# First attention of an eight-stage block: constant operand rows written once in SBUF, band tables one step sooner

**Trace summary.** The page is one execution under the profiler, slowest core; times in us unless marked ns, Lnnn a source line. Parts: engine busy times, 40 slices in busy tenths (PEclk is TensorE's granted clock), DMA queues, the critical chain, the costliest instruction groups (busy, mean ns, idle before and its releaser), DMA issues. The chain is left out here.

```text
span 3158.5 us, 60245 instructions
## 1 busy us (share of the span) xinstructions
PE 2455.4 (78%) x20734; PEld 1552.3 (49%) x20734; DVE 2087.4 (66%) x3493; ACT 1548.1 (49%) x2590; POOL 890.9 (28%) x1311
## 2 busy tenths in 40 slices
PE   3699999999767777758679678647888888866667
PEld 1466676666535545537547437422332333334454
DVE  4688888888786576568696396456566556644554
ACT  1466666666444344338554254223444444443443
POOL 1443434343262153100070170112222222221220
PEclk7799999999888898879899898876777777878889
DMA  8566666666220011000120120041111111100000
GB/s 201 133 145 143 147 144 144 149 143 148 55 70 15 14 45 25 14 4 1 32 53 6 26 53 5 14 176 37 41 40 40 40 34 37 40 15 5 12 8 21
DMA packets 248665, 195.74 MB, mean 62 GB/s; under 512 B 60884, under 2 KB 213993, under 8 KB 246473
## 3 DMA queue, kind: packets, MB, share of 16 engines
q1 hardware_dynamic: 247976, 192.70, 24.5%
q10 hardware_dynamic: 544, 1.08, 0.3%
HBM read 112.69 MB, written 62.01 MB: 55 GB/s over the span
## 5 line engine op out<-in xcount | busy, mean ns | idle before, releaser
L2338 ACT ACTIVATE dh_probT<-dh_tt 128x1024 f32<-128x1024 f32 x288 | 291.5, 1028 | 369.2 <-PE dh_tt L2110 369.2
L772 DVE TENSOR_REDUCE ah_negmax<-ah_scores 128x1 f32<-128x1024 f32 x256 | 313.5, 1225 | 8.8
L2271 DVE TENSOR_REDUCE dh_tile_max<-dh_sa 128x8 f32<-128x1024 f32 x192 | 234.7, 1222 | 110.9 <-PE dh_sa L2075 110.5
L817 ACT ACTIVATE ah_prob<-ah_scores,ah_negmax 128x1024 f32<-128x1024 f32 x256 | 284.6, 1112 | 18.5 <-DVE ah_negmax L772 13.8
L669 PE MATMUL ah_turned<-ident_s,ah_prob 128*128 128x128 f32 x2048 | 273.9, 277 | 8.1 <-DVE ah_probT L757 7.6
L801 ACT ACTIVATE ah_probT<-ah_turned 128x512 f32<-128x512 f32 x256 | 153.7, 600 | 220.9 <-PE ah_turned L669 220.9
L847 POOL TENSOR_TENSOR ah_far<-ah_masks,ah_raw 128x512 f32<-128x512 f32 x128 | 134.3, 1049 | 404.4 <-ACT ah_raw L807 399.5
L669 PEld LDWEIGHTS ah_turned<-ident_s,ah_prob 128*128 128x128 f32 x2048 | 232.4, 146 | 23.0 <-issue 16.4
L2139 PE MATMUL dh_outp<-dh_probT,dh_v 128*32 128x512 f32 (+3 forms) x1536 | 236.8, 661 | 3.3 <-ACT dh_outT L2343 2.5
L757 DVE COPY ah_probT<-ah_turned 128x512 f32<-128x512 f32 x256 | 175.4, 685 | 30.1 <-PE ah_turned L669 30.0
L2271 DVE TENSOR_REDUCE dh_tile_max<-dh_sb 128x4 f32<-128x512 f32 x192 | 132.0, 688 | 91.9 <-PE dh_sb L2075 91.9
(11 more groups left out here) (500 smaller groups left out, 6022.1 us busy)
## 6 DMA issues: line engine op xcount, KB each, us to landing
aa_win<-ah_band SPq DMA_DIRECT2D x128, 256.0 KB, 4.2
ah_pwin<-aa_win SPq DMA_DIRECT2D x128, 192.0 KB, 3.3
ah_cwin<-aa_win SPq DMA_DIRECT2D x128, 192.0 KB, 3.6
ffn0a_v_prev<-ffn0a_v_own SPq DMA_DIRECT2D x14, 520.0 KB, 4.6
ffn1a_v_prev<-ffn1a_v_own SPq DMA_DIRECT2D x14, 520.0 KB, 4.4
dh_q_s<-df_qh SPq DMA_DIRECT2D x64, 96.0 KB
dh_k_s<-df_kh SPq DMA_DIRECT2D x64, 96.0 KB
dh_q_t<-df_qh SPq DMA_DIRECT2D x64, 96.0 KB, 2.4
```

Source lines behind the costliest of these rows:

```text
L772: dve.tensor_reduce(negmax[:, s % 2:s % 2 + 1], row, AX.X, ALU.max, negate=True).then_inc(max_ready, 1)
L817: act.activation(prob[:, s % 2, :], scores[:, s % 2, :, :].rearrange("p b c -> p (b c)"), ACT.Exp, bias=negmax[:, s % 2:s % 2 + 1], accum_ ...
L2271: dve.tensor_reduce(dst, src, AX.X, ALU.max).then_inc(s_max, 1)
L2338: act.activation(probT[:, j], tt[:, (TS * par + j) % 2], ACT.Exp).then_inc(exp_done, 1)
```

**Old kernel.**

| What | Value |
|---|---|
| median of 3 runs | 3176.82 us |
| profiled execution, own time | 3160.18 us |
| its span | 3158.5 us |
| span of the heads stage (first score matmul 108.25, last window addition 830.5) | 722 us |
| window 67 to 86 us: PE, DVE, ACT, POOL busy; DMA share | 0, 0, 0, 0 us of 19; 0.77 |
| window 300 to 450 us: PE, DVE, ACT, POOL busy; DMA share | 139.6, 128.7, 103.1, 60.7 us of 150; 0.62 |
| TensorE clock granted, 45 to 120 us / 150 to 750 us | 0.50 / 1.00 |
| whole execution: PE, DVE, ACT, POOL busy | 78%, 66%, 49%, 28% |

**Task.**

```python
q, k, v = split_heads(h @ Wq + bq), split_heads(h @ Wk + bk), split_heads(h @ Wv + bv)
scores = einsum('bhqd,bhkd->bhqk', q, k) / scale
pos_k = (rel_embeddings @ Wk + bk)                      # 64 positions
c2p = take_along_axis(einsum('bhqd,hpd->bhqp', q, pos_k), clip(rel + 32, 0, 63))
p2c = take_along_axis(einsum('bhkd,hpd->bhkp', k, pos_k), clip(-rel + 32, 0, 63))
scores = scores + (c2p + swapaxes(p2c, -1, -2)) / scale
probs = softmax(scores)
out = einsum('bhqk,bhkd->bhqd', probs, v) @ Wo + bo + hidden_states   # then a layer norm
```

**Patch.** The 18 far rows are made up of 6 rows of data that change with the head, and 12 of ones or zeros. The operand tiles move from the heads stage to the outer stage. GpSimd sets them to zero in the prepare stage and nine small DMAs put the ones in; the 26 stores of constants to DRAM, half of them issued by ScalarE, are gone, as are the 12 stores of a compact copy (kxf). The load of each head then brings 6 far rows for each operand in place of 9 or 18; the one of kx now reads with a stride instead of from the compact copy. The number of load DMAs of a head stays 9. In the heads stage the band of tile pair 0 of head g+2 is made at step 7 of head g, and pairs 1 to 3 of head g+1 at steps 0 to 2 rather than 1 to 3.

```diff
-        def store_constants(eng, b):
-            eng.wait_ge(filled, 3)
-            gs = slice(b * HEADS, (b + 1) * HEADS)
-            eng.dma_start(qf[gs, 6:9, :], ones[:]).then_inc(constants, 16)
-            for half in range(2):
-                r = half * FARROWS
-                for sign in range(2):
-                    for rows, src in ((slice(r, r + 3), (ones, zeros)[sign]), (slice(r + 3, r + 6), (zeros, ones)[sign])):
-                        eng.dma_start(kf[sign, gs, rows, :], src[:]).then_inc(constants, 16)
-                        if sign != half:
-                            eng.dma_start(kxf[gs, rows, :], src[:, :, 0:SEQ // 2]).then_inc(constants, 16)
+        def set_ones(sp):
+            n = 0
+            sp.wait_ge(cleared, len(ops))
+            one = ones[0:3, 0:2, 0:SEQ // 2].rearrange("r a (t c) -> r a t c", t=QT)
             for half in range(2):
+                r = STACK + 3 * half
+                for par in range(2):
+                    dst = ops["q"][r:r + 3, par, :].rearrange("r (t h c) -> r t h c", t=QT, h=2)[:, :, half, :]
+                    sp.dma_start(dst, one[:, par]).then_inc(stored, 16)
+                    n += 1
+            for name, at in (("kp", (6, 12)), ("km", (9, 15))):
+                for r in at:
+                    sp.dma_start(ops[name][STACK + r:STACK + r + 3], ones[0:3, 0:2, :]).then_inc(stored, 16)
+                    n += 1
+            sp.dma_start(ops["kx"][STACK + 9:STACK + 15].rearrange("r a t c -> r a (t c)"),
+                         ones[0:6, 0:2, 0:SEQ // 2]).then_inc(stored, 16)
+            return n + 1
...
                 ln.norm.gpsimd(pool)
+                for operand in ops.values():
+                    pool.memset(operand[:], 0.0).then_inc(cleared, 1)
...
-                        for half in range(2):
-                            rows = slice(half * FARROWS + 6, half * FARROWS + 9)
-                            sp.dma_start(kf[sign, gs, rows, :], far_k).then_inc(stored, 16)
-                        own = slice((1 - sign) * FARROWS + 6, (1 - sign) * FARROWS + 9)
-                        for part in range(3):
-                            sp.dma_start(kxf[gs, own][:, part].rearrange("g (t c) -> g t c", t=QT),
-                                         far_k[:, part].rearrange("g (t h c) -> g t h c", t=QT, h=2)[:, :, 0, :]).then_inc(stored, 16)
-                        n += 6
-                sp.wait_ge(constants, 16 * 13 * BATCH)
+                        for kind, r in ((sign, 0), (sign, 3), (2, 3 - 3 * sign)):
+                            sp.dma_start(kf[kind, gs, r:r + 3, :], far_k).then_inc(stored, 16)
+                        n += 4
                 sp.wait_ge(stored, 16 * n)
...
                 for c in range(NCH):
                     ln.keep(act, c)
-                store_constants(act, 0)
                 act.wait_ge(evac, 8)
...
-                    far = slice(STACK, KROWS)
-                    upper, lower = slice(STACK, STACK + FARROWS), slice(STACK + FARROWS, KROWS)
+                    far, upper, lower = (slice(STACK + r, STACK + r + 6) for r in (0, 6, 12))
...
-                                     (kx_s[far, par].rearrange("r t c -> r (t c)"), kxf[g])):
+                                     (kx_s[far, par], halves(kf[2, g])[:, :, 0, :])):
...
-                sp.wait_ge(ops_clear, 3)
                 load_band(0, 0)
...
-                sp.wait_ge(ops_clear, 4)
                 load_head(0, 0)
...
-                        if more and t < PAIRS:
-                            if t == 0:
-                                pe.wait_ge(band_ops[1 - par], 48 * (i + 1 + par))
-                            pe.wait_ge(band_raw, PAIRS * (2 * i + par + 1) + t)
-                            band_tiles(t, 1 - par)
+                        if more and t < PAIRS - 1:
+                            pe.wait_ge(band_raw, PAIRS * (2 * i + par + 1) + t + 1)
+                            band_tiles(t + 1, 1 - par)
+                        if not last and t == QT - 1:
+                            pe.wait_ge(band_ops[par], 48 * (i + 2))
+                            pe.wait_ge(band_raw, PAIRS * (2 * i + par + 2))
+                            band_tiles(0, par)
...
-                for operand in (tb_s, qb_s, kb_s, q_s):
-                    dve.memset(operand[:], 0.0).then_inc(ops_clear, 1)
...
-                        if t < PAIRS and not (last and par == 1):
-                            keep_band(t, PAIRS * (2 * i + par + 1) + t + 1)
+                        if t < PAIRS - 1 and not (last and par == 1):
+                            keep_band(t + 1, PAIRS * (2 * i + par + 1) + t + 2)
+                        if t == QT - 1 and not last:
+                            keep_band(0, PAIRS * (2 * i + par + 2) + 1)
...
                         if not (last and par == 1):
-                            pool.wait_ge(win_stored, 64 * (2 * i + par + 1))
-                            for pair in range(PAIRS):
-                                finish_band(pair, PAIRS * (2 * i + par + 1) + pair + 1)
+                            for pair in range(1, PAIRS):
+                                if pair == PAIRS // 2:
+                                    pool.wait_ge(win_stored, 64 * g1)
+                                finish_band(pair, PAIRS * g1 + pair + 1)
+                        if not last:
+                            pool.wait_ge(win_stored, 64 * g1 + 32)
+                            finish_band(0, PAIRS * (g1 + 1) + 1)
```

More of the change, by code:

```diff
@@ L243, in attn_a @@
         qh = st.dram("qh", (G, STACK, SEQ), BF16)
-        qf = st.dram("qf", (G, FARROWS, SEQ), BF16)
+        qf = st.dram("qf", (G, 6, SEQ), BF16)
         kh = st.dram("kh", (G, STACK, SEQ), BF16)
-        kf = st.dram("kf", (2, G, 2 * FARROWS, SEQ), BF16)
-        kxf = st.dram("kxf", (G, 2 * FARROWS, SEQ // 2), BF16)
+        kf = st.dram("kf", (3, G, 6, SEQ), BF16)
         tab = st.dram("tab", (G, STACK, 2 * P), BF16)
@@ L251, in attn_a, with attn_a_prepare @@
         win = st.dram("win", (2, 2, QT, SKEW))
-        attn_a_prepare(nc, x, d, cst, xn, vh, qh, qf, kh, kf, kxf, tab, win, inv_scale)
-        attn_a_heads(nc, cst, ctx, vh, qh, qf, kh, kf, kxf, tab, win)
+        ops = {n: st.sb(n, [KROWS, 2, SEQ], BF16) for n in ("q", "kp", "km", "qb", "kb")}
+        ops["kx"] = st.sb("kx", [KROWS, 2, QT, 64], BF16)
+        ops["tb"] = st.sb("tb", [KROWS, 2, 2 * P], BF16)
+        attn_a_prepare(nc, x, d, cst, xn, vh, qh, qf, kh, kf, tab, win, ops, inv_scale)
+        attn_a_heads(nc, cst, ctx, vh, qh, qf, kh, kf, tab, win, ops)
         attn_a_finish(nc, x, d, cst, xn, ctx)
-def attn_a_prepare(nc, x, d, cst, xn, vh, qh, qf, kh, kf, kxf, tab, win, inv_scale):
+def attn_a_prepare(nc, x, d, cst, xn, vh, qh, qf, kh, kf, tab, win, ops, inv_scale):
     ident = cst["ident"]
@@ L279, in attn_a_prepare @@
         ones = st.sb("ones", [HEADS, 3, SEQ], BF16)
-        zeros = st.sb("zeros", [HEADS, 3, SEQ], BF16)
         zwin = st.sb("zwin", [P, 2056])
@@ L295, in attn_a_prepare @@
         fsplit, fhigh, fmid = st.sem("fsplit"), st.sem("fhigh"), st.sem("fmid")
-        stored, constants = st.sem("stored"), st.sem("constants")
-        def store_constants(eng, b):
-            eng.wait_ge(filled, 3)
-            gs = slice(b * HEADS, (b + 1) * HEADS)
-            eng.dma_start(qf[gs, 6:9, :], ones[:]).then_inc(constants, 16)
-            for half in range(2):
-                r = half * FARROWS
-                for sign in range(2):
-                    for rows, src in ((slice(r, r + 3), (ones, zeros)[sign]), (slice(r + 3, r + 6), (zeros, ones)[sign])):
-                        eng.dma_start(kf[sign, gs, rows, :], src[:]).then_inc(constants, 16)
-                        if sign != half:
-                            eng.dma_start(kxf[gs, rows, :], src[:, :, 0:SEQ // 2]).then_inc(constants, 16)
+        stored, cleared = st.sem("stored"), st.sem("cleared")
+        def set_ones(sp):
+            n = 0
+            sp.wait_ge(cleared, len(ops))
+            one = ones[0:3, 0:2, 0:SEQ // 2].rearrange("r a (t c) -> r a t c", t=QT)
+            for half in range(2):
+                r = STACK + 3 * half
[10 more added lines that the diff above has]
+            return n + 1
         def load(sp):
@@ L321, in load @@
             sp.dma_start(head_of[:], d["head_of"]).then_inc(loaded, 16)
-            sp.wait_ge(filled, 3)
+            sp.wait_ge(filled, 2)
             for slot in range(2):
@@ L327, in load @@
                     sp.dma_start(flat, zwin[:, 0:QT * 257].rearrange("p (t c) -> p t c", t=QT)).then_inc(stored, 16)
-            store_constants(sp, 1)
         def fill(pool):
@@ L331, in fill @@
             pool.memset(ones[:], 1.0).then_inc(filled, 1)
-            pool.memset(zeros[:], 0.0).then_inc(filled, 1)
         ln = NormTurn(nc, st, x, xn, xT, 1e-5, ident, banks[:, 6:8, :])
@@ L344, in _ @@
                 load(sp)
-                n = 4
+                n = 4 + set_ones(sp)
                 sp.wait_ge(t_done, 4)
```

(22 more changed lines are left out.)

**Outcome.** The kernel needs nearly the same time, 0.21% more.

The change makes the kernel slightly slower: a median of 3182.68 us over 20 runs (3175.99 to 3187.34) against 3175.10 us over 20 runs of the kernel before (3166.75 to 3185.06), ratio 1.0021 with a 95% interval of 1.0014 to 1.0028, so about 7 us.

A forecast was written before the change was run, and what follows sets the result against it. The prediction took store issue to bound the prepare stage and SyncE's serial loop the heads stage; 17 us before the heads plus about 9 us over 31 loops made 26 us, giving 3151 us, range 3133 to 3165.

The forecast's parts named there:

- SyncE's serial loop sets the period, and the sooner band buys nothing by itself: Heads stage: SyncE's loop sets the 22.6 us period, hardly waits for the band (1.7 us in all), shortens only by issue.
- Two q far loads of six rows should cost a third less than of nine, -0.6 us: Heads stage, SyncE's queue: both loads took 1.91 us for nine rows each; six rows save 0.6 us per loop.
- The kx far load becomes strided, +0.3 us: Heads stage, SyncE's queue: the load, 0.28 us from the compact copy, costs 0.3 us more per loop when strided.
- -0.3 us per head: Heads stage: net issue change of q and kx far loads, 31 times, about 9 us gained.
- The prepare stage gives 15 us and the start of the heads stage 2: Split of q and k about 9 us sooner, fewer stores 6 us, heads loads not waiting for VectorE's clears 2 us.
- the 17 of the forecast: Before the first head: sum of the gains in the prepare stage and at the heads stage's start, 17 us.
- fall in time that is idle: Prepare stage: GpSimd's clears and the nine small DMAs were to fall in idle time.
- The rival of the prediction: Heads stage: strided issue does not fall with rows, kx rises to 0.95 us; +0.67 us per loop, 21 us, about 3181 us.

**Why the prediction was wrong.**

**The main cause.** The kernel is 7 us slower because one small load became slow to issue, and the queue that issues it sets the pace of the stage. The last load of each head, the far rows of kx, takes 0.79 us on SyncE's queue when it reads every second block of 64 columns of six rows, and took 0.28 us when it read 18 whole rows of a compact copy. SyncE works through one serial loop per head (issue twelve operand loads, store half a window, wait for it to land, read it back, twice), and that loop sets the pace of PE. With the other loads it makes the issue 7.61 instead of 7.16 us per head, 31 heads times 0.45 is 14 us lost, against 9 us won ahead of the first head, where the 26 stores of constants and the 12 of the compact copy are gone. With the same six rows read without the stride (a kernel that leaves out the picking of every second block), the load took 0.27 us to issue and the kernel 3165.5 us, 0.9969 of the kernel before; with the strided load issued twice it took 3209.7 us, 1.0096.

**SyncE's serial loop sets the period, and the sooner band buys nothing by itself: right.** The prediction held that the queue of SyncE, not PE, sets the time of a head. With the band put back to its old steps the period of a head stayed at 23.50 us (23.49 in the changed kernel) and SyncE waited 0.3 us for it in 670 us. With the sooner band alone added to the kernel before, the ratio was 0.9988 (0.9975 to 1.0002). What was added to the issue of a head, or taken from it, came back in the period: 0.89 us added by issuing the load twice, 0.94 measured; 0.47 taken away with the stride, 0.46 measured. PE's busy share of 93% (139.6 of 150 us) did not argue against it, since PE could only do a head's work once its window had come. The Trainium skill, page "Perfetto Trace Analysis", section "What 'DMA-bound' means", says that a kernel may be bound on the issuing sequencer, when its track is solid DMA slices. By that rule one would have passed this queue over: it waits 223 of 670 us. It binds nonetheless, since its waits and its issue are in series.

**Two q far loads of six rows should cost a third less than of nine, -0.6 us: wrong, and the step that failed most.** Medians over the stage: 837 ns for nine rows, 792 ns for six, 0.09 us saved per head for both. The prediction took the issue time as proportional to rows, with no row at hand of the same pattern in two sizes. That missed by 0.51 us per head, 16 us of the kernel. What stood in the trace should have warned it: the strided load of 48 rows of kx takes 0.62 us, less than the strided one of nine rows.

**The kx far load becomes strided, +0.3 us: right in sign, short by 0.2.** It went from 0.28 to 0.79 us. Together with the q loads the forecast was -0.3 us per head; measured is +0.45, which also has 0.06 us more for the kp far load (0.39 to 0.45). That is a miss of 0.75 us times 31, 23 us, and it turns the sign of the whole.

**The prepare stage gives 15 us and the start of the heads stage 2: right in sign, too large.** Forecast were 9 us from a sooner split of q and k, 6 from fewer stores of far terms, and 2 from loads that no longer wait for VectorE's clears. From profile to profile, the split started 6.6 us sooner (34.09 against 40.64). From there to the end of the last store's issue it was 39.8 instead of 42.9 us, 3.1 won. The stage closed 4.4 us behind that store instead of 2.6, 1.8 lost, so that it ended 7.9 us sooner (GpSimd's first operation of the next stage moved from 86.16 to 78.23 us). The loads then began 0.4 us behind the close instead of 2.6, the 2 us that were forecast, and took 10.6 instead of 9.4 us up to the first window store, 1.3 lost. Together the first window store came 8.8 us sooner, for the 17 of the forecast.

The stores were mis-sized in what replaces them. The twelve stores of the compact copy did take 9.0 us of issue, but the other stores of far terms, sixteen now and twelve before, took 13.2 us instead of 7.5; the four of q's far terms alone, unchanged in number, took 4.0 instead of 2.5. The forecast had 2 us for this. Why they issue more slowly was not looked into.

The split lost 2.5 us of its 9 because GpSimd's clears were to "fall in time that is idle". GpSimd was idle, but VectorE was not. The clears on GpSimd and the operations on VectorE beside them, after:

```profile
19.36 1.96 DVE L432 TENSOR_SCALAR ap_far_w<-ap_head_of,ap_table 128x16 f32<-128x16 f32 x4
19.44 1.79 POOL L348 MEMSET aa_km<- 66x2048 bf16 x1
19.91 1.53 DVE L435 CAST ap_tparts<-ap_table 128x256 bf16<-128x256 f32 x1
21.19 2.00 POOL L348 MEMSET aa_qb<- 66x2048 bf16 x1
21.48 0.43 DVE L437 TENSOR_TENSOR ap_trest<-ap_table,ap_tparts 128x256 f32<-128x256 f32 x1
21.94 1.39 DVE L439 CAST ap_tparts<-ap_trest 128x256 bf16<-128x256 f32 x1
...
33.30 0.75 DVE L447 TENSOR_SCALAR ap_val<-ap_banks,ap_bk 128x512 f32<-128x512 f32 x1 [0.36 <-PE ap_banks L397]
```

The same operations before:

```profile
21.88 0.65 DVE L431 TENSOR_SCALAR ap_far_w<-ap_head_of,ap_table 128x16 f32<-128x16 f32 x4
22.43 0.29 DVE L434 CAST ap_tparts<-ap_table 128x256 bf16<-128x256 f32 x1
23.22 0.29 DVE L438 CAST ap_tparts<-ap_trest 128x256 bf16<-128x256 f32 x1
...
30.84 0.75 DVE L446 TENSOR_SCALAR ap_val<-ap_banks,ap_bk 128x512 f32<-128x512 f32 x1
```

And with the band at its old steps, which has the same prepare stage as the changed kernel:

```profile
20.22 6.03 DVE L435 CAST ap_tparts<-ap_table 128x256 bf16<-128x256 f32 x1
...
25.52 0.52 POOL L348 MEMSET aa_tb<- 66x512 bf16 x1
```

The first cast takes 0.29 us in both profiles without the clears, and 0.66, 1.18, 1.53 and 6.03 us in the four with them; in each of the four it ends 0.2 us after one of the clears ends (at 21.23 us in the changed kernel; in the rows just above behind the last clear, at 26.04). From the first of these operations to VectorE's first evacuation of the projection it is 4.35 us (19.36 to 23.71) instead of 2.01 (21.88 to 23.89), 2.3 us lost. The rows overlap, so their durations do not add up. No run left out the clears; this is read from six profiles.

PE, whose first two matmuls of 512 columns (two records each) are done at 20.71 us, then stands for 3.90 us until VectorE has emptied a bank. PE's matmuls behind that wait, and the windows 19:23, 23:27 and 27:31 us (length, busy time of PE, PEld, DVE, ACT, POOL, granted clock, DMA share, GB/s), after:

```profile
24.61 2.05 PE L397 MATMUL ap_banks<-ap_xT,ap_Wq 128*128 128x512 f32 x2 [3.90 <-DVE ap_val L445]
...
28.15 1.92 PE L397 MATMUL ap_banks<-ap_xT,ap_Wq 128*128 128x512 f32 x2
```
```profile
19.00:23.00 4.00, 1.71 (x4) 0.40 (x3) 3.90 (x9) 0.00 (x0) 4.00 (x3) 1.00 1.09 298
23.00:27.00 4.00, 2.40 (x3) 1.18 (x4) 2.39 (x5) 0.00 (x0) 3.44 (x4) 0.61 1.10 294
27.00:31.00 4.00, 4.00 (x6) 1.28 (x5) 1.94 (x3) 0.00 (x0) 0.00 (x0) 0.54 0.27 68
```

Two of the matmuls before, the first of the eight and a later one:

```profile
21.24 2.07 PE L396 MATMUL ap_banks<-ap_xT,ap_Wq 128*128 128x512 f32 x2
...
25.71 1.02 PE L396 MATMUL ap_banks<-ap_xT,ap_Wk 128*128 128x512 f32 x2
```

The granted clock went from 1.00 (2.4 GHz) to 0.50 (1.2 GHz) after that idle time, and stayed there from 24 to 30 us, while four matmuls took 1.4 to 2.1 us each (1.0 to 1.1 before, the first two left out); before it was 1.00 in all three windows. Slow matmuls were there before too, though: the first two took 2.07 and 1.58 us at a granted clock that reads 1.00, where the first two after took 1.12 and 1.02, and the traces do not say why. From the first evacuation to the end of the last it is 10.3 us instead of 7.7, 2.6 us lost. So the last evacuation ends at 34.05 us instead of 31.59, 2.5 us later, though VectorE had come to its small operations 2.5 us sooner (19.36 against 21.88).

The clock does not fall in every execution. It fell to 0.50 in the three profiles in which PE stood for 3.5, 3.9 and 7.3 us at this place, and stayed at 1.00 with the kx far load unstrided, where the same prepare stage let PE stand for 1.4 us. There the first window addition came at 97.7 us; with the band at its old steps, the 7.3 us, it came at 103.5 us, and in the changed kernel at 100.9. The Trainium skill, page "SBUF — State Buffer", section "SBUF: two separate sides", states that VectorE and GpSimd share a pair of ports as an exclusive lock, held for a whole instruction, and that a VectorE operation contends for it in a two-port mode or, with two inputs in SBUF, against a GpSimd operation that reads SBUF. The trace agrees: the casts end just behind the clears, and the subtraction of two tensors, beside a clear, which reads nothing, kept its 0.43 us (0.42 before). That the casts ran in a two-port mode, no run shows. At the other end of the stage, the DMA engines still had a share of 0.57 from 74.0 us, when SyncE's last store had been issued (73.88), to the close at 78.2. That the queues drained there is read from the trace; no run took it apart.

**The sum.** Forecast -17 - 9 = -26 us. Measured -9 + 14 = +5 us by the stretches, +7 us by the timed runs (+4 to +9); the rest is within what the other stages vary by in single profiles (2314 to 2321 us from the first matmul of the next stage to the end, in six profiles). The same sum holds for the other kernels: with the same 9 us won ahead, without the stride -9 - 1 = -10 us, and -10 by the timed runs; with the load issued twice -9 + 42 = +33 us, and +31 (+22 to +38) by the timed runs. The rival of the prediction, in which the issue cost of strided loads does not fall with their rows and kx rises to the 0.95 us of a q load, was right in its mechanism, and its 3181 us are near the 3182.7 measured. That nearness is partly luck: its price per head (+0.67 where +0.45 was measured) was 7 us too high and the 17 us it was set against 8 us too much. The prediction gave a time within 0.2% of before, where that 3181 us lies, a chance of 0.08, and one slower by over 0.2%, where the measured ratio just lies, 0.04: both far too low for a sum that rested on an issue time never seen at two sizes.

**What to carry to other kernels.**

Where one queue issues loads and waits for its own stores in turn, a load costs its issue time on that queue, whatever its bytes: taking 2% of the bytes away (3.29 to 3.22 MB per head) bought nothing that could be seen, and the stride of one 6 KB load cost 16 us over 31 rounds. Price a changed access pattern from a row of the same pattern, not by scaling rows. Weigh a strided load in a loop against a compact copy made once: the twelve stores of the copy cost 9.0 us of issue in the stage ahead, the strided load 16 us over the loop. No run had the copy together with the rest of the change. Before filling an "idle" engine, look at what its neighbour is doing in that time: beside GpSimd's fills a VectorE cast of 0.29 us took 0.66 to 6.03 us, and in three of four profiles PE, which stood behind it, then lost half of its clock.

**What the hardware showed that was not expected.**

- Issue time follows the pattern, hardly the rows: strided in blocks of 64 bf16, on both sides, 837 ns for 9 rows and 792 ns for 6; strided on the DRAM side only, 0.79 us for 6 rows but 0.62 us for 48; contiguous, 0.27 us for 6 rows and 0.28 for 18. Why few strided rows cost more than many was not tested. The pattern alone does not settle it either: the far loads of kp and km, six contiguous rows each from the same DRAM tensor, take 0.45 and 0.27 us, one behind the other in every head. The same two took 0.39 and 0.28 us with 18 rows.
- The landing of the same stores differs from profile to profile, and follows neither the loads alone nor the steps of the band alone: the two waits of a head, issue of the stores included, sum to 9.81 us in one profile and to 10.06 to 10.19 us in five others, which over 31 heads is 8 to 12 us of 3175. Each of the six is a different kernel, so it is not shown that one kernel varies as much. A single profile cannot show a difference of 0.3% here.
- GpSimd's fill of 66x2048 bf16 takes 1.79 to 2.00 us. A VectorE cast of 0.29 us beside such fills ended 0.2 us after one of them, but not always after the first: once it took 6.03 us, past the ends of four fills, until the last was done.
- With the extra load PE waited longer and its granted clock in the heads stage fell to 0.95 to 0.98 in stretches of 150 us, where it had been 1.00 in the profile of before and 0.98 to 1.00 in that of the changed kernel. PE's wait for windows alone does not set it: it was 47.2 us with the extra load and 48.9 us with the band at its old steps, where the clock stayed at 0.99 to 1.00.
